# Cross-attention and FFN on one core: weight scaling on ScalarE, a last FFN in three rounds, and the last two pairs' rests regrouped

### What does this kernel compute?

```python
def _L0_xattn_ref(x, context, Wq, Wkv, Wout, bout):
    q = jnp.einsum('oc,bcn->bon', Wq, x)
    kv = jnp.einsum('oc,bcm->bom', Wkv, context)
    k, v = jnp.split(kv, 2, axis=1)
    q, k, v = (split_heads(q), split_heads(k), split_heads(v))      # 8 heads of 64
    sim = jnp.einsum('bhdi,bhdj->bhij', q, k)
    attn = jax.nn.softmax(sim, axis=-1)
    out = jnp.einsum('bhij,bhdj->bhid', attn, v)
    ...
    return jnp.einsum('oc,bcn->bon', Wout, out) + bout[None, :, None]

def _L0_ffn_ref(x, gate_w, up_w, down_w, gate_s, up_s, down_s):     # hidden 256, inter 704
    g = jnp.einsum('th,ih->ti', xf, gate_w) * gate_s
    u = jnp.einsum('th,ih->ti', xf, up_w) * up_s
    hdn = jax.nn.silu(g) * u
    return jnp.einsum('ti,hi->th', hdn, down_w) * down_s

x = x + _L0_xattn_ref(_layernorm(x, axis=-1), ctx_2048, Wq, Wkv, Wout, bout)
x = x + _L0_ffn_ref(_layernorm(x, axis=-1), gate_w, up_w, down_w, gate_s, up_s, down_s)
```

### Which lines change?

Four things change. The steps `scale_gu` and `scale_d` move from GpSimd to ScalarE. The attention weights are loaded over 128 partitions instead of 64, with two heads on top of each other. The last pair's FFN runs in three rounds (2, 3 and 1 instead of 0 and 1), and its down product in two parts. All eight `p_lo` of pair 31 are taken by DVE and all eight of pair 30 by GpSimd (before, DVE took two of pair 30 and four of pair 31). The lists of the first and of the last pairs are written anew for all engines; the loop's lists stay.

```diff
-WARM, WARM_N = 32, 32
+WARM, PAD, WARM_N = 14,22, 32
...
 ACT_BEFORE = script("""
-    load_kvo.0 xn.0 c_hi.0 x_hi.0 xn.1 x_hi.1 wout_t.0 load_gate.0 c_hi.1 ones:1.0 xn.2 k_hi:b.0 k_hi:a.0
-    load_down.0 c_hi.2 ones:0.0 ffn_hi:3.0 x_hi.2 max_row:b.0 g_hi:b.0 ffn_hi:0.0 max_row:a.0 c_hi.3 k_hi:b.1
+    load_kvo.0 xn.0 c_hi.0 x_hi.0 load_gate.0 wout_t.0 c_hi.1 xn.1 ones:1.0 xn.2 x_hi.1 x_hi.2 k_hi:b.0
+    load_down.0 k_hi:a.0 scale_gu.0 ones:0.0 g_hi:b.0 c_hi.2 ffn_hi:3.0 xn.3 scale_d.0 max_row:a.0 max_row:b.0
...
 POOL_BEFORE = script("""
-    rstd.0 rstd.1 c_lo.0 x_lo.0 rstd.2 x_lo.1 c_lo.1 scale_gu.0 rstd.3 scale_d.0 p_lo:2a.0 p_lo:3a.0 p_lo:0b.0
+    rstd.0 c_lo.0 x_lo.0 rstd.1 rstd.2 rstd.3 x_lo.1 c_lo.1 rstd.4 rstd.5 c_lo.2 p_lo:2a.0 p_lo:3a.0 p_lo:1b.0
...
 SP_BEFORE = script("""
-    load_c.0 load_x.0 load_x.1 load_pair.0 load_q.0 load_up.0 load_x.2 load_x.3 load_c.1 move.0 load_x.4 load_c.2
+    load_c.0 load_q.0 load_c.1 load_x.0 load_x.1 load_x.2 move.0 load_c.2 load_x.3 load_up.0 load_x.4 load_c.3
...
 PE_AFTER = script("""
-    s:0a.31/w1 down.28/n6 yt.30/n4 s:0b.31/w0 gu:1.29/n5 av:1a.31/w1 s:2b.31/w0 gu:0.29/w3 av:0b.31/w0 av:0a.31/w1
-    av:1b.31/w2 xt.30/n3 down.29/n1 yt.31/n7 gu:1.30/n5 gu:0.30/w0 xt.31/n6 gu:0.31/w3 gu:1.31/n4 down.30/n5
-    down.31/n6
+    s:1b.31/w3 xt.29/n2 s:1a.31/w0 down.28/n3 s:0a.31/w3 gu:1.29/n1 yt.30/n2 s:2b.31/w3 gu:0.29/w2 av:0a.31/w3
+    av:1a.31/w1 av:0b.31/w0 av:1b.31/w3 down.29/n5 xt.30/n6 yt.31/n0 gu:1.30/n3 gu:0.30/w2 xt.31/n7 down.30/n5
+    gu:2.31/n0 gu:3.31/n1 gu:1.31/n2 down.31/n5 down:1.31/c5
...
 DVE_AFTER = script("""
-    nmr2.29 up:0.28 norm:0b.30 rsum:0a.30 norm:0a.30 r_lo:3a.31 rsum:1b.30 norm:1b.30 h_lo:0.28 r_lo:1b.31
-    g_lo:a.31 finish.28 xt_lo.29 r_lo:3b.31 x2.30 stats2.30 gate:1.29 mean2.30 rsum:1a.31 eps2.30 up:1.29
-    norm:1a.31 nmr2.30 r_lo:1a.31 h_lo:1.29 gate:0.29 rsum:0b.31 up:0.29 norm:0b.31 rsum:0a.31 h_lo:0.29
+    norm:0b.30 r_lo:2a.31 h_lo:0.28 rsum:0a.30 norm:0a.30 r_lo:3a.31 rsum:1b.30 norm:1b.30 g_lo:a.31 xt_lo.29
+    r_lo:0b.31 r_lo:1b.31 finish.28 r_lo:1a.31 gate:1.29 x2.30 up:1.29 stats2.30 r_lo:0a.31 r_lo:3b.31 r_lo:2b.31
+    rsum:0a.31 h_lo:1.29 gate:0.29 norm:0a.31 rsum:1a.31 up:0.29 rsum:0b.31 mean2.30 norm:1a.31 eps2.30 h_lo:0.29
...
 POOL_AFTER = script("""
-    rstd2.29 sum:0a.30 sum:1a.30 sum:2a.30 sum:0b.30 sum:1b.30 sum:2b.30 p_lo:2a.31 p_lo:0a.31 rstd2.30 p_lo:0b.31
-    p_lo:2b.31 sum:0a.31 sum:1a.31 sum:2a.31 rstd2.31
+    p_lo:2b.30 p_lo:0a.30 p_lo:3b.30 sum:0a.30 sum:0b.30 sum:1b.30 sum:1a.30 sum:2b.30 sum:2a.30 rstd2.30
+    sum:0a.31 sum:1a.31 sum:2a.31 rstd2.31
...
+    ROUNDS += [["g0", "g1", "u0", "u1"], ["g2", "g3", "u2", "u3"]]
+    WIDE = {0: (0, 4), 2: (0, 2), 3: (2, 4)}
...
-        wk2, wv2 = raw(H, 2, D), raw(H, 2, D)
-        wq_sb, wout_sb, woutT = raw(H, D), raw(HC), raw(HC)
+        wk2, wv2 = raw(H // 2, 2, D), raw(H // 2, 2, D)
+        wq_sb, wout_sb, woutT = raw(H // 2, D), raw(HC), raw(H // 2, D)
...
+            def weight_products(own, other, where):
+
+                for hp in range(H // 2):
+                    for odd in range(2):
+                        half, dst = slice(odd * D, (odd + 1) * D), tile_at(where)[:, odd * 512 + hp * D:odd * 512 + (hp + 1) * D]
+                        last = mm(dst, own[half, hp].rearrange("p a c -> p (a c)"), other[half, hp, :], start=True, stop=True)
+                return last
+
+            def small_products(count_of, dst):
+                for _ in range(count_of):
+                    mm(dst[:, 0:WARM_N], ident16[:], ident16[:, 0:WARM_N], start=True, stop=True)
...
             def ffn_weights(e, n, where):
                 what, first_k, end_k = FFN_GROUPS[n]
+                if FFN_TURN[n] == 1:
+                    small_products(PAD, tile_at(where))
...
             def down(pr, k, where):
+
                 dst = bank(int(where[1]))[:, 0:N]
-                pe.wait_ge(done["h_lo"], count("h_lo", pr, final("h_lo", pr, range(2))))
+                halved = isinstance(pr.g, int) and ("gu", 2, "", 2 * pr.g + pr.off) in DONE
+                needed = ((2, 3), (1,))[k] if halved else (0, 1)
+                pe.wait_ge(done["h_lo"], count("h_lo", pr, final("h_lo", pr, needed)))
...
-                for n, (a, b) in enumerate(passes):
+                own = (slice(0, 12), slice(12, None))[k] if halved else slice(None)
+                for n, (a, b) in list(enumerate(passes))[own]:
...
+            def scaled(own, col):
+                return nc.scalar.activation(own, own, ACT.Copy, scale=col)
+
+            def scale_gu(e, k):
+                act.wait_ge(ld_f, 8 * 16)
+                for col in (gs_col[:, 0:FT], us_col[:, 0:FT], ts_col[:]):
+                    last = scaled(col, SC)
+                last.then_inc(cols_scaled, 1)
+                act.wait_ge(cols_scaled, 1)
+                for k in range(FT):
+                    scaled(gate_raw[:, k, :], gs_col[:, k:k + 1])
+                    scaled(up_raw[:, k, :], us_col[:, k:k + 1])
+                scaled(tail_raw, ts_col[:]).then_inc(set_done["scale_gu"], 1)
...
-            def scale_gu(e, k):
-                pool.wait_ge(ld_f, 8 * 16)
...
-                for k in range(FT):
-                    G.tensor_scalar(gate_raw[:, k, :], gate_raw[:, k, :], gs_col[:, k:k + 1], None, ALU.mult)
-                    G.tensor_scalar(up_raw[:, k, :], up_raw[:, k, :], us_col[:, k:k + 1], None, ALU.mult)
-                G.tensor_scalar(tail_raw, tail_raw, ts_col[:], None, ALU.mult).then_inc(set_done["scale_gu"], 1)
```

More of the change, by code:

```diff
@@ L50, in banks_of @@
         return [(int(where[1]),)]
+    if where[0] == "c":
+        return []
     return [(2 * int(d), 2 * int(d) + 1) for d in where[1:]]
@@ L83 @@
[L83 to L101, removed]
+    set_t.0/n0 set_a.0/w2 set_b.0/w0 k:b.0/f3 k:a.0/h1 mx:1b.0/w20 mx:0a.0/w02 mx:0b.0/w13 g:b.0/h1 mx:1a.0/w32
@@ new lines @@
+    ffn:3.0/n0 k:b.1/f2 mt:a.0/n7 mt:b.0/n6 ffn:0.0/w0 s:3a.0/w3 s:2a.0/w1 k:a.1/f0 mx:1b.1/w32 s:3b.0/w1 g:a.0/f2
+    s:1a.0/w1 s:1b.0/w3 s:0b.0/w0 mx:0a.1/w12 s:0a.0/w3 mx:0b.1/w20 g:b.1/h1 s:2b.0/w3 mt:b.1/n1 ffn:4.0/n0
+    mx:1a.1/w23 ffn:1.0/w1 av:1a.0/w0 mt:a.1/n7 av:0b.0/w2 k:b.2/f0 s:3a.1/w3 s:2a.1/w1 mx:1b.2/w23 k:a.2/h0
+    av:0a.0/w1 g:a.1/f2 s:1a.1/w3 s:3b.1/w1 s:1b.1/w0 mx:0a.2/w23 s:0b.1/w1 av:1b.0/w0 mx:0b.2/w23 g:b.2/h1
+    s:0a.1/w0 s:2b.1/w2 mt:b.2/n1 ffn:5.0/n0 mx:1a.2/w32 ffn:2.0/w1 av:1a.1/w3 yt.0/n0 av:0b.1/w2 mt:a.2/n7
@@ new lines @@
+    k:b.3/f0 s:3a.2/w3 s:2a.2/w1 mx:1b.3/w23 k:a.3/h0 av:0a.1/w1 g:a.2/h2 s:1a.2/w3 s:3b.2/w1 s:1b.2/w0
+    mx:0a.3/w32 s:0b.2/w1 av:1b.1/w0 g:b.3/f1 mx:0b.3/w23 xt.0/n0 s:0a.2/w2 s:2b.2/w1 gu:1.0/n1 mx:1a.3/w23
+    mt:b.3/n0 gu:0.0/w1 yt.1/n5 mt:a.3/n0 av:1a.2/w3 av:0b.2/w2 k:b.4/f0 s:3a.3/w3 s:2a.3/w1 mx:1b.4/w23 k:a.4/h0
+    av:0a.2/w1 g:a.3/h2 s:1a.3/w3 s:3b.3/w1 s:1b.3/w0 mx:0a.4/w23 s:0b.3/w1 av:1b.2/w0 g:b.4/h1 mx:0b.4/w23
+    xt.1/n1 down.0/n0 s:0a.3/w3 s:2b.3/w1 gu:1.1/n1 mx:1a.4/w32 gu:0.1/w1 yt.2/n7 mt:b.4/n0 av:1a.3/w2 mt:a.4/n0
@@ new lines @@
+    av:0b.3/w3 k:b.5/f0 s:3a.4/w2 s:2a.4/w1 mx:1b.5/w32 k:a.5/h0 av:0a.3/w1 g:a.4/h2 s:1a.4/w3 s:3b.4/w1 s:1b.4/w0
+    mx:0a.5/w23 s:0b.4/w1 av:1b.3/w0 g:b.5/h1 mx:0b.5/w32 xt.2/n0 down.1/n1 s:0a.4/w2 yt.3/n0 s:2b.4/w1
+    mx:1a.5/w32 gu:1.2/n1 gu:0.2/w1 mt:a.5/n0 mt:b.5/n6 av:0b.4/w2 av:1a.4/w3 k:b.6/h0 s:3a.5/w2 s:2a.5/w1
+    mx:1b.6/w32 k:a.6/h0 av:0a.4/w1 g:a.5/f2 s:1a.5/w3 s:3b.5/w1 s:1b.5/w0 mx:0a.6/w23 s:0b.5/w1 av:1b.4/w0
+    g:b.6/h1 mx:0b.6/w23 xt.3/n1 down.2/n0 s:0a.5/w3 s:2b.5/w1 gu:1.3/n0 mt:b.6/n1 mx:1a.6/w23 gu:0.3/w1 mt:a.6/n4
@@ new lines @@
+    yt.4/n5 av:1a.5/w3 av:0b.5/w2 k:b.7/f0 s:3a.6/w3 s:2a.6/w1 mx:1b.7/w32 k:a.7/h0 av:0a.5/w1 g:a.6/f2 s:1a.6/w3
+    s:3b.6/w1 s:1b.6/w0 mx:0a.7/w32 s:0b.6/w1 av:1b.5/w0 g:b.7/h1 mx:0b.7/w23 xt.4/n0 down.3/n1 s:0a.6/w2
+    s:2b.6/w1 gu:1.4/n1 mx:1a.7/w23 gu:0.4/w1 yt.5/n0 mt:b.7/n6 av:1a.6/w2 mt:a.7/n7 k:b.8/h0 s:3a.7/w3 av:0b.6/w2
+    s:2a.7/w1 mx:1b.8/w23 k:a.8/h0 av:0a.6/w1 g:a.7/f2 s:1a.7/w3 s:3b.7/w1 s:1b.7/w0 mx:0a.8/w32 s:0b.7/w1
+    av:1b.6/w0 g:b.8/h1 mx:0b.8/w23 xt.5/n1 down.4/n0 s:0a.7/w2 s:2b.7/w1 gu:1.5/n1 mx:1a.8/w23 mt:b.8/n0
@@ L102 @@
+    gu:0.5/w1 av:1a.7/w3 mt:a.8/n1 yt.6/n0 av:0b.7/w2 k:b.9/f0 s:3a.8/w3 s:2a.8/w1 mx:1b.9/w32 k:a.9/h0 av:0a.7/w1
+    g:a.8/h2 s:1a.8/w3 s:3b.8/w1 s:1b.8/w0 mx:0a.9/w32 s:0b.8/w1 av:1b.7/w0 g:b.9/f1 mx:0b.9/w23 xt.6/n0 down.5/n1
+    s:0a.8/w2 s:2b.8/w1 gu:1.6/n0 mx:1a.9/w23
 """)
 ACT_BEFORE = script("""
-    load_kvo.0 xn.0 c_hi.0 x_hi.0 xn.1 x_hi.1 wout_t.0 load_gate.0 c_hi.1 ones:1.0 xn.2 k_hi:b.0 k_hi:a.0
-    load_down.0 c_hi.2 ones:0.0 ffn_hi:3.0 x_hi.2 max_row:b.0 g_hi:b.0 ffn_hi:0.0 max_row:a.0 c_hi.3 k_hi:b.1
@@ new lines @@
+    tanh:0.2 h_hi:1.2 max_row:b.5 x_hi.8 max_row:a.5 p_hi:0a.4 h_hi:0.2 k_hi:b.6 exp:3a.5 c_hi.8 exp:2a.5 xn2.3
+    p_hi:2a.5 k_hi:a.6 g_hi:a.5 exp:1a.5 exp:3b.5 exp:1b.5 p_hi:3a.5 exp:0b.5 p_hi:0b.5 p_hi:1b.5 g_hi:b.6 xt_hi.3
```

(99 more changed lines are left out.)

207 lines of the change are left out of this document (72 added, 135 removed).

### Where does the old version spend its time?

The page is one execution under the profiler, slowest core; times in us unless marked ns, Lnnn a source line. Parts: engine busy times, 40 slices in busy tenths (PEclk is TensorE's granted clock), DMA queues, the critical chain, the costliest instruction groups (busy, mean ns, idle before and its releaser), DMA issues.

```text
span 875.7 us, 32548 instructions
## 1 busy us (share of the span) xinstructions
PE 831.5 (95%) x12490; PEld 651.6 (74%) x12490; DVE 756.1 (86%) x1271; ACT 759.5 (87%) x1036; POOL 773.5 (88%) x594
## 2 busy tenths in 40 slices
...
GB/s 184 166 115 70 103 89 101 99 109 69 92 114 88 105 89 75 105 114 109 88 101 86 75 108 114 105 92 97 87 75 112 114 104 94 106 70 107 61 8 19
DMA packets 68142, 83.62 MB, mean 95 GB/s; under 512 B 13104, under 2 KB 39088, under 8 KB 68080
## 3 DMA queue, kind: packets, MB, share of 16 engines
...
## 4 chain that ended last, share of the span: by engine, by line
PE 56%; DVE 22%; issue 8%; ACT 7%; DMA 3%; SPq 3%; POOL 1%; DVEq 0%; ACTq 0%; POOLq 0%
PE duo L703 11%; PE duo L704 10%; DVE nmax L1031 6%; PE duo L837 6%; PE duo L715 5%; PE duo L784 4%; PE duo L826 4%; PE duo L738 3%; PE duo L740 3%; PE duo L739 3%; ACT p_f L905 3%; PE duo L778 2%; DVE late L1112 2%; DVE heads L1048 2%; PE duo L761 2%
## 5 line engine op out<-in xcount | busy, mean ns | idle before, releaser
L1223 POOL TENSOR_TENSOR p_lo<-p_f,p_hi 128x1024 f16<-128x1024 f32 x250 | 532.6, 2146 | 22.0 <-ACT p_hi L857 21.3
L1031 DVE TENSOR_REDUCE nmax<-duo 128x4 f16<-128x1024 f32 x256 | 308.2, 1220 | 57.6 <-PE duo L715 56.8
L905 ACT ACTIVATE p_f<-duo 128x1024 f32<-128x1024 f32 x256 | 252.5, 1029 | 28.7 <-PE duo L704 17.6
L857 ACT ACTIVATE p_hi<-p_f 128x1024 f16<-128x1024 f32 x256 | 265.0, 1059 | 0.3
L703 PE MATMUL duo<-xc,km 128*128 128x256 f16 x1024 | 240.0, 275 | 7.5 <-DMA km<-kk_lo 3.1
L704 PE MATMUL duo<-xc,km 72*128 72x256 f16 x1024 | 239.6, 275 | 0.0
L738 PE MATMUL duo<-g_hi,p_hi 128*128 128x65 f16 x2048 | 197.9, 194 | 1.5 <-DVE gu_lo L1022 0.6
L739 PE MATMUL duo<-g_lo,p_hi 128*128 128x64 f16 x2048 | 197.9, 192 | 0.0
L740 PE MATMUL duo<-g_hi,p_lo 128*128 128x65 f16 x2048 | 197.8, 193 | 0.0
L738 PEld LDWEIGHTS duo<-g_hi,p_hi 128*128 128x128 f16 x2048 | 186.7, 97 | 3.6 <-DVE gu_lo L1022 0.9
L739 PEld LDWEIGHTS duo<-g_lo,p_hi 128*128 128x128 f16 x2048 | 186.1, 98 | 0.9
...
## 6 DMA issues: line engine op xcount, KB each, us to landing
km<-kk_hi SPq DMA_DIRECT2D x128, 256.0 KB, 3.9
km<-kk_lo SPq DMA_DIRECT2D x128, 128.0 KB, 2.4
...
```

The source lines that it names most:

```text
L857: return nc.scalar.activation(o, i, ACT.Copy)
L905: nc.scalar.activation(p_f[:, e.off % 2, u].rearrange("p h n -> p (h n)"), in_bank("s", e, u), ACT.Exp).then_inc(done["exp"], 1)
L1031: V.tensor_reduce(nmax[:, e.off % 2, it, 4 * odd:4 * odd + 4], in_bank("mx", e, it, odd).rearrange("p (h n) -> p h n", n=N), AX_X, ALU.max ...
L1223: G.tensor_tensor(row(p_lo[:, e.off % 2, u]), row(p_f[:, e.off % 2, u]), row(p_hi[:, e.off % 2, u]), ALU.subtract).then_inc(done["p_lo"], 1)
```

### How long did it take before?

| what | value |
|---|---|
| time before | 876.65 us (874.23 to 877.62) |
| profiled execution | 877.69 us, span 875.7 us |
| TensorE (PE) busy | 831.5 us, 95% |
| DVE busy | 756.1 us, 86% |
| ScalarE (ACT) busy | 759.5 us, 87% |
| GpSimd (POOL) busy | 773.5 us, 88% |
| chain that ended last | PE 56%, DVE 22%, issue 8%, ACT 7% |

### Faster or slower?

The kernel now needs 0.94% more time.

The changed kernel took 884.26 us against 876.65 us, a ratio of 1.0094 (1.008 to 1.0109): 0.9% slower, where faster by 0.7% was forecast. The profiled execution took 886.79 us, 2.5 us above that median, and its span is 885.0 us.

The account below looks back on a forecast made before the run. TensorE was taken to set the pace in the middle, leaving gains only in the first pairs and last two: 3 + 1.5 + 2 = 6.5 us, hence 870.2 us, between 865 and 877.

Parts of the forecast that it names:

- TensorE sets the pace in the middle: Middle of the kernel, 440 to 660 us: TensorE busy 216.5 of 220 us, so time can be won only at the ends.
- The lead: First pairs: weight scaling on ScalarE takes about 4.6 us instead of 10.3, batch moves go earlier; some 3 us gained.
- The rests of the probabilities regrouped: Last pairs: eight rests on DVE cost 10 to 14 us instead of 13.7 for six; 1.5 us counted of up to 3.
- The down product in two parts: At the end: DVE's 3.05 us wait shrinks, with about 0.9 us of product left behind the last round; 2 us gained.
- The strongest way to the other side: Lead: scaling, some 7 us, lands on ScalarE's exponentials and roundings, losing 5 us; 878 or 882 us; slower given 0.12.

### Why was the prediction wrong?

The forecast was 870.2 us, 6.5 us faster; the kernel took 884.26 us, 7.6 us slower.

The main cause is the place of one step in TensorE's list. The new list has the down product of pair 30 in front of the gate and up rounds of pair 31. That product needs the last rest of pair 30's hidden layer, which DVE had ready at 870.6 us; the rounds could have run from 867.3 us, when their own input was there, and began at 873.5 us. TensorE waited 4.36 us, its granted clock then fell to 1.2 GHz for the products behind the wait, and the last two finishing steps lay 8.65 us apart instead of 4.68. With that product moved behind the rounds the kernel took 878.19 us, 6 us less; with the last FFN in two rounds, which also puts it behind them, 879.87 us.

The finishing step is a pair's last step on DVE. The times between its starts for pairs 24, 27, 29 and 31 show where the time went (us, one profile each):

| kernel | 24 to 27 | 27 to 29 | 29 to 31 |
|---|---|---|---|
| before | 74.65 | 38.13 | 15.99 |
| changed | 77.55 | 38.94 | 20.29 |
| changed, down product of pair 30 behind the rounds | 77.46 | 37.31 | 14.49 |
| the same, keys of pair 30 first on the DMA queue | 75.96 | 38.94 | 14.50 |
| changed, last FFN in two rounds | 77.10 | 38.95 | 15.15 |
| changed, rests shared out as before | 77.52 | 44.81 | 20.85 |
| changed, all lists of the last pairs as before | 74.66 | 38.10 | 15.15 |
| the same, last FFN in three rounds, down product of pair 30 behind them | 74.63 | 38.12 | 14.49 |

Of the 8.0 us that the changed kernel loses here, 4.3 are in the last stretch, and moving the one step gives 5.8 us there. Of the 2.9 us in the first stretch, 1.5 come back with the keys moved first. The 0.8 us in the middle go with the clock: the three executions of 38.94 and 38.95 us had granted clocks of 0.66 to 0.89 in parts of that stretch, and the one of 37.31 us had full clock.

Step by step:

1. *"TensorE sets the pace in the middle, and the loop isn't touched."* Right: 216.51 us of 220 busy before and after.
2. *The lead, 3 us from scaling on ScalarE and earlier moves.* Wrong. With the lead changed and the lists of the last pairs left as they were, the kernel took 876.26 us beside 875.71 us, a ratio of 1.0006 (0.9984 to 1.0028). The price of the scaling was right: eleven instructions of about 0.49 us on ScalarE, 4.5 us in all, as its timeline after the change shows:

```profile
21.43 0.51 ACT L908 ACTIVATE late<-late,gs_col 128x256 f32<-128x256 f32 x1
...
25.45 0.49 ACT L908 ACTIVATE late<-late,ts_col 128x256 f32<-128x256 f32 x1
```

What failed is that the transposes of the weights would follow it. The trace of the kernel before put TensorE's idle 2.03 us in front of them down to DVE's maxima, not to the scaling, and the same stretch after has these waits:

```profile
26.13 0.61 PE L796 MATMUL duo<-b_lo,xc 64*128 64x512 f16 x2 [1.41 <-DVE nmax L1079]
...
29.21 1.09 PE L707 MATMUL duo<-ident,late 128*128 128x128 f32 x4
32.69 1.01 PE L779 MATMUL duo<-xc,a_hi 128*128 128x256 f16 x4 [2.39 <-DMA xc<-stage]
```

The scaling ends at 25.94 us instead of 27.9 us, but the new list has other products, which wait for the maxima, and small ones ahead of the transposes, so these begin at 29.21 us instead of 28.01, and the next product then waits 2.39 us for a transfer.

3. *The rests of the probabilities regrouped, 1.5 us.* The price on DVE was right, and the gain was not reached. Eight rests took 11.0 us (mean 1.41 us) against 13.7 us for six (mean 2.28), inside the 10 to 14 us of the forecast. But the stretch from pair 27 to pair 29, in which they run, took 38.94 us against 38.13 before; at full clock it took 37.31, so the new lists give 0.8 us there at most. The forecast left out GpSimd's sums over heads of pair 30, of which TensorE waits for the last. In the changed kernel, beside the rests on DVE, the six sums take 8.8 us:

```profile
837.43 2.18 POOL L1271 TENSOR_TENSOR heads<-heads 128x512 f32<-128x512 f32 x1 [2.60 <-DVE heads L1096]
840.13 3.74 POOL L1271 TENSOR_TENSOR heads<-heads 128x512 f32<-128x512 f32 x3 [0.52 <-DVE heads L1096]
843.83 2.90 POOL L1271 TENSOR_TENSOR yT<-heads 128x128 f32<-128x128 f32 x2
```

and with the lists of the last pairs as before, where two rests run beside them, 6.8 us:

```profile
833.90 2.95 POOL L1271 TENSOR_TENSOR heads<-heads 128x512 f32<-128x512 f32 x2 [2.50 <-DVE heads L1096]
836.93 0.46 POOL L1271 TENSOR_TENSOR yT<-heads 128x128 f32<-128x128 f32 x1
837.34 2.94 POOL L1271 TENSOR_TENSOR heads<-heads 128x512 f32<-128x512 f32 x2
840.36 0.46 POOL L1271 TENSOR_TENSOR yT<-heads 128x128 f32<-128x128 f32 x1
```

TensorE waited 1.91 us for the last one. What the regrouping is worth by itself isn't shown: with the rests alone shared out as before the kernel took 891.81 us, but there TensorE stood for 4.08 us, until the rest that its new list needs first was done (853.11 us, TensorE's start 853.21), and GpSimd took that rest third.

4. *The down product in two parts, 2 us.* The step that failed worst. The term priced the split and put the order in which TensorE meets it at nothing; as ordered, the last two finishing steps moved 4.0 us further apart. The term was also too large: with the down product of pair 30 behind the rounds, three rounds take 0.66 us less than two from pair 29 to pair 31 (14.49 against 15.15 us), with the new lists of the last pairs and with those of before alike. DVE's last wait of 3.05 us in the profile of before held a down product of 2.88 us, the greater part of it at the lower clock (0.73 of full speed in the mean); at full clock it takes 2.03 us. The same lists in another execution (15.15 us against 15.99) had full clock there, after a wait of TensorE just as long, 2.1 us, so that part is no gain of the split. The timed runs, 874.41 us with three rounds against 876.26 us with two, come near the 2 us of the forecast, but their intervals overlap, and the traces show 0.66 us of it.

5. *The strongest way to the other side, ScalarE's chain in the lead, 878 to 882 us.* It named the wrong place. The lead showed no loss; the loss was in the last pairs.

What is left between the 878.19 us with the down product moved and the 876.26 us with all lists of the last pairs as before lies between the finishing steps of pairs 24 and 27: 77.46 us against 74.66. TensorE waits there 1.4 us for the keys of pair 30, whose move stands behind a store and another move on the DMA queue. With the keys moved first that stretch takes 75.96 us, and the kernel took 875.67 us; what makes up the other 1.3 us of the stretch isn't shown.
